# Last expert's outputs by tile, output rows in memory by partition, statistics merged by quarters, root from ScalarE's square root

## The chip, the cores and the metric

The kernel runs on one core of a Trainium2 chip. A core has TensorE (PE, matmuls), VectorE (DVE), ScalarE (ACT), GpSimd (POOL) and SyncE (SP, which here only issues DMAs). They run their own instruction streams and meet at semaphores. The metric is the device time of one launch in microseconds (us): the kernel before takes 470.76 us, the median of 3 runs from 470.67 to 471.91.

## The reference, cut to what matters

```
x: (8, 256, 128); H=16 heads of 64; E=8 experts, F=512, top 2, cap = 2048/8*1.25 = 320 rows each
mod = (silu(c) @ wmod).reshape(8, 6, 1, 128)                # sa, ca, ga, sb, cb, gb
h = layernorm(x) * (1 + ca) + sa
x = x + ga * attention(h)                                    # relative bias, causal softmax, Wp, bp
h = layernorm(x) * (1 + cb) + sb
# the mixture of experts, over all tokens flattened
logits = h @ Wr + br; top 2 experts of each token, softmax of the two -> gate
each expert takes the cap pairs (token, rank) with the highest gate
y = gelu(h[tok] @ W1[e] + b1[e]) @ W2[e] + b2[e]
out = zeros.at[tok].add(y * gate) + h
out = layer_norm(out) * gamma + beta                         # (o - mean) * rsqrt(var + 1e-5)
x = x + gb * out
```

There are 2048 tokens of 128 values, so 16 tiles of 128 tokens. Each expert has CAP = 320 slots, 2560 in all, or 20 tiles of 128 slots; two experts share 5 tiles.

## The kernel before

**Staging.** A start stage folds weights and loads inputs. The attention runs in 37 software-pipelined steps and takes most of the time. Then the router picks experts (a radix search for the 320th gate of each expert), and finds for each slot the token and rank that sit in it. Then come the experts, and after them a final stage: the sum of both ranks' rows, a layer norm over all 16 tiles at once, and the output.

**The slots' rows.** `ye_dram` holds 4096 rows of 128 values, one for each pair of token and rank. In the view `by_token` (lines 384 to 390) the row of token t*128 + p and rank k is 2*(t*128 + p) + k, so the two rows of a token are neighbours (1 KB) and those of the next tile lie 128 KB on. Rank 1's rows are set to zero at the start and rank 0's rows to h after the attention, both by one DMA of SP each. A slot holds `held` = 2*token + rank + 1, read from PSUM as a high part (t) and a low part (2p + k + 1). From it VectorE makes `token_of` (lines 1298 and 1299, for the gathers), `row_of` (1301 and 1302, for the scatters) and `rank_is` (1305 to 1307). Empty slots get a row that is out of bounds, and nothing is written for them.

**The experts.** For each expert e: GpSimd's indirect DMAs gather the rows (line 531, 20 in all, one for each tile of slots), TensorE transposes them (895), multiplies by W1 (904), ScalarE applies Gelu (644), and TensorE multiplies by W2 (`second`, lines 906 to 920). An expert's 320 outputs lie in three parts (`y_tiles`): two tiles of 128 and one of 64 rows. All three go to one PSUM bank (6 or 7, by turns), and `y_ready` is raised once after the last of them. VectorE's `y_out` (1342 to 1351) waits for that, scales the three parts by their gates, adds a base made before (b2 times the gate, and h for rank 0), and raises `y_copied` for each. GpSimd waits for those counts in order and scatters each tile of slots to `ye_dram` (542). TensorE's order of work is first(e), transposes of e+1, second(e-1), so that second(6) and second(7) follow each other at the end.

**The final stage.** SP waits until all 20 scatters have landed and issues four loads of a quarter (4 tiles, 512 KB) each into `y_got` (402). VectorE takes each quarter in turn: add both ranks (1366), `bn_stats` of its 4 tiles (1370). After the last quarter it merges all 16 with `bn_aggr` (1374), and then makes 1/sqrt(var + eps) of a 128x16 tile in 13 dependent steps (`rsqrt_step`, an integer first guess and three Newton steps). Then line 1380 makes -mean*rstd, on which ScalarE waits; ScalarE normalizes 12 tiles (651) and VectorE 4 (1383). VectorE multiplies by gamma*gb and adds the residual quarter by quarter (283, 286), and SP stores each quarter (407).

The order of work on each engine is the order in the code; nothing plans it. Two DMAs of one queue start in order.

Of the kernel before, what the change touches and what calls it, by code (L numbers as in the profile page):

```python
# [5 lines left out]
def adaln_attention_moe_kernel(nc, x, Wq, Wk, Wv, Wp, bp, rel_table, Wr, br, W1, b1, W2, b2,  # L6
# [18 lines left out]
    P = 128  # L25
# [39 lines left out]
    with ctx:  # L65
# [32 lines left out]
        zeros = sb("zeros", [P, C])  # L98

# [28 lines left out]
        held = sb("held", [P, 2, SLOT_TILES])  # L128
# [124 lines left out]
        out_made, st_out = sem("out_made"), sem("st_out")  # L253
        last_norm = sem("last_norm")
# [34 lines left out]
        def y_tiles(e):  # L289

            whole, mid = PAIR // 2, PAIR // 2
            if e % 2 == 0:
                return [(t, 0, P) for t in range(whole)] + [(mid, 0, HALF)]
            return [(mid, HALF, P)] + [(t, 0, P) for t in range(mid + 1, PAIR)]

# [57 lines left out]
        def _(sp):  # L353
# [30 lines left out]
            by_token = ye_dram.rearrange("(t p k) n -> p t k n", p=P, k=2)  # L384
# [165 lines left out]
        def _(act):  # L550
# [96 lines left out]

            for s, (lo, hi) in enumerate(CHUNKS[:ON_ACT]):
# [7 lines left out]
        def _(pe):  # L656
# [251 lines left out]
            def second(e):  # L908
# [4 lines left out]
                for k, (tile, first_row, end_row) in enumerate(y_tiles(e)):  # L913
                    lo = tile * P + first_row - CAP * (e % 2)
                    for f in range(FT):
                        last = mm(banks[first_row:end_row, 6 + e % 2, k * C:(k + 1) * C],  # L916
                                  gT[:, e % 2, f, lo:lo + end_row - first_row], w2_sb[:, e, f, :],
                                  start=f == 0, stop=f == FT - 1)
                last.then_inc(y_ready, 1)
# [11 lines left out]
        def _(dve):  # L931
# [357 lines left out]
            for i in range(2 * NT):  # L1289
# [11 lines left out]
            link(v.tensor_scalar(held[:, 1, :], held[:, 0, :], 0.5, NOWHERE + 1.0, op0=ALU.is_lt, op1=ALU.mult))  # L1301
            v.scalar_tensor_tensor(row_of[:, :], held[:, 0, :], -1.0, held[:, 1, :], op0=ALU.add, op1=ALU.add
                                   ).then_inc(row_made, 1)
# [3 lines left out]
            link(v.tensor_scalar(rank_is[:, :, 0], rank_is[:, :, 1], -1.0, 1.0, op0=ALU.mult, op1=ALU.add))  # L1307
# [34 lines left out]
            def y_out(e):  # L1342
                dve.wait_ge(y_ready, e + 1)
                bank = banks[:, 6 + e % 2, 0:3 * C].rearrange("p (t n) -> p t n", t=3)
                dve.wait_ge(base_made, e + 1)
                for k, (tile, first_row, end_row) in enumerate(y_tiles(e)):
                    at_ = PAIR * (e // 2) + tile
                    v.scalar_tensor_tensor(y_sb[first_row:end_row, e // 2, tile, :], bank[first_row:end_row, k, :],
# [14 lines left out]

            for s, (lo, hi) in enumerate(CHUNKS):
                dve.wait_ge(ld_y[s], 16)
                v.tensor_tensor(hn[:, lo:hi, :], y_got[:, lo:hi, 0, :], y_got[:, lo:hi, 1, :], op=ALU.add
                                ).then_inc(fin_main, 1)
                dve.wait_ge(fin_main, s + 1)
                for t in range(lo, hi):
                    last = v.bn_stats(stats[:, t, :], hn[:, t, :])  # L1370
            last.then_inc(fin_main, 1)
            dve.wait_ge(fin_main, len(CHUNKS) + 1)
            for t in range(NT):
                last = v.bn_aggr(mv[:, t, :], stats[:, t, :])
            last.then_inc(fin_main, 1)
# [42 lines left out]
```

## Time and profile before

| | |
|---|---|
| median of 3 runs | 470.76 us (470.67 to 471.91) |
| the profiled execution's own time | 470.58 us |
| its span | 468.8 us |
| busy: PE, DVE, ACT, POOL | 386.4, 326.1, 267.6, 196.5 us |
| mean granted TensorE clock | 0.929 of full speed |

The span runs from the first to the last instruction or transfer; the rest of the execution's time, 1.78 us, lies around it. Busy shares are means over stages: in the last 30 us of this kernel TensorE does nothing. "Chain of waits" is the chain of work that ended last, followed back from the end.

### The profile page before, as it was taken

Reading aid. Unit: us, or ns where it says so; the run is one execution under the profiler, and the core shown is the slowest. Engines: PE = TensorE matmul, PEld = TensorE weight load, DVE = VectorE, ACT = ScalarE, POOL = GpSimd, SP = SyncE. Lnnn points to the kernel's source line nnn. Section 1 sums busy time; section 2 is a strip of 40 time slices with the busy share of each in tenths; the row PEclk is TensorE's granted clock in tenths of the full one; section 3 lists DMA queues with packets and bytes.
Section 4 is the critical chain, followed back from the end, with each engine's and each line's share of the span. In section 5 each row is a group of like instructions: output and inputs, shape, how many; then the busy total and the mean of one; then the engine's idle time right before and its main releaser. Section 6 shows DMA issues by size and latency. Waiting matters only on the chain.

```text
span 468.8 us, 8001 instructions
## 1 busy us (share of the span) xinstructions
PE 386.4 (82%) x2530; PEld 328.4 (70%) x2531; DVE 326.1 (70%) x1321; ACT 267.6 (57%) x806; POOL 196.5 (42%) x219
## 2 busy tenths in 40 slices
PE   3678999999999999999999999997446748999400
PEld 1667898888887987897898898786345523888300
DVE  3867777778777778778778877865576582566266
ACT  1448887887787877876987887684110001344004
POOL 3039666642633642552544435333200007775500
PEclk9979999999999999999999999999859759999955
DMA  9895000000000000000000000000089005350053
GB/s 197 277 317 120 2 1 1 2 0 2 1 1 1 2 1 1 1 1 1 1 2 0 2 2 0 3 0 2 0 211 324 7 2 45 47 29 21 4 179 89
DMA packets 34297, 22.26 MB, mean 47 GB/s; under 512 B 15528, under 2 KB 31288, under 8 KB 34128
## 3 DMA queue, kind: packets, MB, share of 16 engines
q1 hardware_dynamic: 32016, 19.89, 15.4%
q0 software_dynamic: 1280, 1.67, 3.9%
q8 instruction: 20, 0.33, 0.3%
q10 hardware_dynamic: 960, 0.20, 0.2%
q14 instruction: 21, 0.17, 0.1%
HBM read 17.16 MB, written 5.57 MB: 48 GB/s over the span
## 4 chain that ended last, share of the span: by engine, by line
PE 55%; DVE 21%; ACT 9%; DMA 6%; issue 5%; SPq 2%; POOL 1%; POOLq 0%; ACTq 0%; DVEq 0%
PE banks L805 10%; PE banks L703 8%; PE banks L705 8%; PE banks L704 8%; PE banks L744 6%; PE banks L916 5%; ACT S L580 5%; PE banks L904 4%; ACT pT L593 3%; DVE kT L1075 3%; DMA mod<-mod_dram 2%; PE banks L863 2%; DVE pT L1075 2%; DVE nw L955 2%; DVE S L1070 2%
## 5 line engine op out<-in xcount | busy, mean ns | idle before, releaser
L484 POOL TENSOR_TENSOR S<-S,rowinv 128x512 f32<-128x512 f32 x64 | 93.9, 1469 | 139.2 <-DVE rowinv L1091 139.2
L580 ACT ACTIVATE S<-S,rowmin 128x128 f32<-128x128 f32 (+1 forms) x256 | 113.5, 447 | 43.5 <-DVE rowmin L1070 43.5
L1075 DVE TENSOR_TENSOR pT<-banks,pT 128x512 fp32r<-128x512 f32 x96 | 66.2, 690 | 42.9 <-ACT pT L593 42.9
L1070 DVE CUSTOM_DVE_ANT_0 S<-banks,bias_sb 128x128 f32<-128x128 f32 (+1 forms) x256 | 76.0, 352 | 18.8 <-PE banks L705 18.7
L593 ACT ACTIVATE pT<-banks 128x512 fp32r<-128x512 f32 x96 | 56.2, 586 | 8.5 <-PE banks L744 8.4
L805 PE MATMUL banks<-uT,G 128*128 128x256 f32 x256 | 60.4, 379 | 0.0
L744 PE MATMUL banks<-ident,S 128*128 128x128 f32 x384 | 57.6, 272 | 1.6 <-DVE pT L1075 1.0
L644 ACT ACTIVATE gT<-banks,b_sb 128x320 f32<-128x320 f32 x32 | 16.9, 527 | 68.2 <-PE banks L904 67.9
L805 PEld LDWEIGHTS banks<-uT,G 128*128 128x128 f32 x256 | 46.2, 190 | 5.0
L744 PEld LDWEIGHTS banks<-ident,S 128*128 128x128 f32 x384 | 45.5, 140 | 5.6 <-DVE pT L1075 1.5
L703 PE MATMUL banks<-pT,h_r 128*128 128x512 f32 (+1 forms) x128 | 43.8, 342 | 6.5 <-DVE kT L1075 3.7
L580 ACT ACTIVATION_READ_ACCUMULATOR S<-S,rowmin 128x1 f32 x256 | 49.0, 191 | 0.0
L1075 DVE TENSOR_TENSOR kT<-banks,kT 128x512 fp32r<-128x512 f32 x64 | 43.6, 687 | 3.5 <-ACT kT L622 3.3
L622 ACT ACTIVATE kT<-banks 128x512 fp32r<-128x512 f32 x64 | 38.1, 599 | 13.7 <-PE banks L705 9.7
L703 PE MATMUL banks<-kT,hTq 128*128 128x512 f32 x96 | 41.7, 435 | 2.2 <-DVE rowmin L1070 2.2
L705 PE MATMUL banks<-pT,h_r 128*128 128x512 f32 (+1 forms) x128 | 43.2, 338 | 0.0
L704 PE MATMUL banks<-pT,h_r 128*128 128x512 f32 (+1 forms) x128 | 43.1, 337 | 0.0
L703 PE MATMUL banks<-hTk,A_r 128*128 128x256 f32 x128 | 39.3, 307 | 2.9 <-DVE hTk L1019 2.7
L605 ACT ACTIVATE uT<-banks 128x512 f32<-128x512 f32 x64 | 37.1, 580 | 5.1 <-PE banks L705 5.1
L704 PE MATMUL banks<-kT,hTq 128*128 128x512 f32 x96 | 37.7, 393 | 0.0
L705 PE MATMUL banks<-kT,hTq 128*128 128x512 f32 x96 | 37.7, 393 | 0.0
L704 PE MATMUL banks<-hTk,A_r 128*128 128x256 f32 x128 | 36.4, 284 | 0.0
(216 smaller groups left out, 743.8 us busy)
## 6 DMA issues: line engine op xcount, KB each, us to landing
mod<-mod_dram SPq DMA_DIRECT2D x1, 2304.0 KB, 10.7
bias_sb<-band_dram SPq DMA_DIRECT2D x1, 2048.0 KB, 10.0
w_sb<-in_L_ffn_W_dram SPq DMA_DIRECT2D x1, 2048.0 KB, 13.5
y_got<-ye_dram SPq DMA_DIRECT2D x4, 512.0 KB, 5.5
ye_dram<-zeros SPq DMA_DIRECT2D x1, 1024.0 KB, 15.4
h_dram<-hn SPq DMA_DIRECT2D x1, 1024.0 KB, 6.9
ye_dram<-hn SPq DMA_DIRECT2D x1, 1024.0 KB, 9.3
out_dram<-out_sb SPq DMA_DIRECT2D x4, 256.0 KB, 2.3
```

What stands on the lines that cost most here:

```text
L484: t_(part, part, rowinv[:, r, HG * k:HG * k + HG].unsqueeze(2) .to_broadcast([P, HG, hi - lo]), op=ALU.mult).then_inc(normed, 1)
L580: nc.scalar.activation(part, part, ACT.Exp, scale=-1.0, bias=rowmin[:, r, k:k + 1], accum_out=rowsum[:, r, k:k + 1]).then_inc(expd, 1)
L593: nc.scalar.activation(pT_part(r, HI, k), banks[:, TP[(3 * (at - LAG_T) + k) % 2], :], ACT.Copy).then_inc(t_high, 1)
L605: nc.scalar.activation(uT[:, at % 2, 2 * k:2 * k + 2, :].rearrange("p h t -> p (h t)"), banks[:, KU[k], :], ACT.Copy).then_inc(u_copied, 1)
L622: nc.scalar.activation(kT[:, at % 2, HI, 2 * k:2 * k + 2, :].rearrange("p h t -> p (h t)"), banks[:, KU[k], :], ACT.Copy).then_inc(k_high, 1)
L703: mm(out_, l(HI), r(HI), start=start, stop=False)
L704: mm(out_, l(HI), r(LO), start=False, stop=False)
L705: return mm(out_, l(LO), r(HI), start=False, stop=stop)
L744: last = tr(banks[:, TP[(3 * (at - LAG_T) + k) % 2], q * P:(q + 1) * P], src, ident[:, :])
L805: last = mm(banks[:, OB, 0:T], G[:, HG * g + j, :], uT[:, r, j, :], start=g == 0 and j == 0, stop=g == NHG - 1 and j == HG - 1)
L1070: v.tensor_tensor_reduce(out=dst, in0=src, in1=row, scale=-1.0, scalar=3e38, op0=ALU.add, op1=ALU.min, accum_out=rowmin[:, r, col:col + 1] ...
L1075: return v.tensor_tensor(dst, src, high.bitcast(f32), op=ALU.subtract)
```

## The change

The sum of the edits, in the diff's words:

- `ye_dram` is read as "(p t k) n": the row of token t*128 + p and rank k becomes 32*p + 2*t + k. The four quarters of `y_got` are then read in runs of 4 KB for each partition instead of 1 KB. `row_of` is worked out anew from the low part, the high part and the rank, in five operations after `rank_is`, where there were two before it.
- The last expert's three parts go to banks 7, 0 and 1, each raises `y_ready`, and `y_out` waits for each by itself. For the other experts nothing but the place of the waits changes.
- `bn_aggr` of quarter s-1 stands between the add and the `bn_stats` of quarter s; those of the last quarter follow at the end. `bn_stats` raises a semaphore of its own for each quarter.
- 1/sqrt(var + eps): VectorE makes var + eps, ScalarE its square root, VectorE the reciprocal z and one Newton step z*(1.5 - 0.5*var*z*z). ScalarE computes a root of a column of the identity (`root_of_one`, never read) between the last Gelu and the wait for var.

```diff
--- before.py
+++ after.py
@@ -96,6 +96,7 @@
 
         lg = sb("lg", [P, TPB + NT, E])
         zeros = sb("zeros", [P, C])
+        root_of_one = sb("root_of_one", [P, 1])
 
 
         rt = sb("rt", [P, 11, NT, E])
@@ -125,7 +126,7 @@
         digit = sb("digit", [P, 2, 2 * NT], bf16)
         ggb = sb("ggb", [P, B, C])
         gbb = sb("gbb", [P, B, C])
-        held = sb("held", [P, 2, SLOT_TILES])
+        held = sb("held", [P, 3, SLOT_TILES])
         token_of = sb("token_of", [P, 2, SLOT_TILES], i32)
         row_of = sb("row_of", [P, SLOT_TILES], i32)
         rank_is = sb("rank_is", [P, SLOT_TILES, 2])
@@ -251,6 +252,7 @@
         f_ready, gelu_done = sem("f_ready"), sem("gelu_done")
         y_ready, y_copied = sem("y_ready"), sem("y_copied")
         out_made, st_out = sem("out_made"), sem("st_out")
+        fin_stat, fin_var, fin_root = sem("fin_stat"), sem("fin_var"), sem("fin_root")
         last_norm = sem("last_norm")
 
         block = ctx.enter_context(nc.Block())
@@ -292,6 +294,10 @@
             if e % 2 == 0:
                 return [(t, 0, P) for t in range(whole)] + [(mid, 0, HALF)]
             return [(mid, HALF, P)] + [(t, 0, P) for t in range(mid + 1, PAIR)]
+
+        def y_bank(e, k):
+
+            return banks[:, (7, 0, 1)[k], 0:C] if e == E - 1 else banks[:, 6 + e % 2, k * C:(k + 1) * C]
 
         def flip(ap):
 
@@ -381,7 +387,7 @@
                          ).then_inc(ld_small, 16)
 
             sp.wait_ge(zero_set, 1)
-            by_token = ye_dram.rearrange("(t p k) n -> p t k n", p=P, k=2)
+            by_token = ye_dram.rearrange("(p t k) n -> p t k n", p=P, k=2)
             sp.dma_start(by_token[:, :, 1, :], zeros[:, :].unsqueeze(1).to_broadcast([P, NT, C])).then_inc(st_ye, 16)
 
 
@@ -645,6 +651,9 @@
                                          bias=b1_sb[:, e, f:f + 1]).then_inc(gelu_done, 1)
 
 
+            nc.scalar.activation(root_of_one[:, :], ident[:, 0:1], ACT.Sqrt)
+            act.wait_ge(fin_var, 1)
+            nc.scalar.activation(nwt[:, 2, :], nwt[:, 0, :], ACT.Sqrt).then_inc(fin_root, 1)
             for s, (lo, hi) in enumerate(CHUNKS[:ON_ACT]):
                 act.wait_ge(fin_stats, 1)
                 for t in range(lo, hi):
@@ -913,10 +922,11 @@
                 for k, (tile, first_row, end_row) in enumerate(y_tiles(e)):
                     lo = tile * P + first_row - CAP * (e % 2)
                     for f in range(FT):
-                        last = mm(banks[first_row:end_row, 6 + e % 2, k * C:(k + 1) * C],
+                        last = mm(y_bank(e, k)[first_row:end_row, :],
                                   gT[:, e % 2, f, lo:lo + end_row - first_row], w2_sb[:, e, f, :],
                                   start=f == 0, stop=f == FT - 1)
-                last.then_inc(y_ready, 1)
+                    if e == E - 1 or k == 2:
+                        last.then_inc(y_ready, 1)
             expert_in(0)
             for e in range(E + 1):
                 if e < E:
@@ -1298,13 +1308,20 @@
             link(v.tensor_scalar(token_of[:, 0, :], held[:, 0, :], -1.0, 0.0, op0=ALU.add, op1=ALU.max))
             v.tensor_scalar(token_of[:, 1, :], token_of[:, 0, :], 1, None, op0=ALU.logical_shift_right
                             ).then_inc(token_made, 1)
-            link(v.tensor_scalar(held[:, 1, :], held[:, 0, :], 0.5, NOWHERE + 1.0, op0=ALU.is_lt, op1=ALU.mult))
-            v.scalar_tensor_tensor(row_of[:, :], held[:, 0, :], -1.0, held[:, 1, :], op0=ALU.add, op1=ALU.add
-                                   ).then_inc(row_made, 1)
             dve.wait_ge(token_made, 1)
             link(v.tensor_scalar(rank_i[:, :], token_of[:, 0, :], 1, None, op0=ALU.bitwise_and))
             link(v.tensor_copy(rank_is[:, :, 1], rank_i[:, :]))
-            link(v.tensor_scalar(rank_is[:, :, 0], rank_is[:, :, 1], -1.0, 1.0, op0=ALU.mult, op1=ALU.add))
+            link.first(v.tensor_scalar(rank_is[:, :, 0], rank_is[:, :, 1], -1.0, 1.0, op0=ALU.mult, op1=ALU.add))
+
+
+
+            link.first(v.tensor_scalar(held[:, 2, :], held[:, 0, :], 0.5, NOWHERE + float(NT), op0=ALU.is_lt, op1=ALU.mult))
+            link(v.tensor_scalar(held[:, 1, :], held[:, 1, :], float(NT), -float(NT), op0=ALU.mult, op1=ALU.add))
+            link(v.scalar_tensor_tensor(held[:, 1, :], high, 2.0, held[:, 1, :], op0=ALU.mult, op1=ALU.add))
+            link(v.scalar_tensor_tensor(held[:, 1, :], rank_is[:, :, 1], 1.0 - NT, held[:, 1, :],
+                                        op0=ALU.mult, op1=ALU.add))
+            v.tensor_tensor(row_of[:, :], held[:, 1, :], held[:, 2, :], op=ALU.add).then_inc(row_made, 1)
+            dve.wait_ge(row_made, 1)
 
 
             def tiles_of(e):
@@ -1340,12 +1357,11 @@
                 last.then_inc(base_made, 1)
 
             def y_out(e):
-                dve.wait_ge(y_ready, e + 1)
-                bank = banks[:, 6 + e % 2, 0:3 * C].rearrange("p (t n) -> p t n", t=3)
                 dve.wait_ge(base_made, e + 1)
                 for k, (tile, first_row, end_row) in enumerate(y_tiles(e)):
+                    dve.wait_ge(y_ready, e + 1 + (k if e == E - 1 else 0))
                     at_ = PAIR * (e // 2) + tile
-                    v.scalar_tensor_tensor(y_sb[first_row:end_row, e // 2, tile, :], bank[first_row:end_row, k, :],
+                    v.scalar_tensor_tensor(y_sb[first_row:end_row, e // 2, tile, :], y_bank(e, k)[first_row:end_row, :],
                                            gate_of[first_row:end_row, at_:at_ + 1],
                                            y_base[first_row:end_row, e % 2, k, :], op0=ALU.mult, op1=ALU.add
                                            ).then_inc(y_copied, 1)
@@ -1361,22 +1377,38 @@
                     y_bases(e + 1)
 
 
+            def merged(s):
+                dve.wait_ge(fin_stat, s + 1)
+                for t in range(*CHUNKS[s]):
+                    last = v.bn_aggr(mv[:, t, :], stats[:, t, :])
+                return last
+
             for s, (lo, hi) in enumerate(CHUNKS):
                 dve.wait_ge(ld_y[s], 16)
                 v.tensor_tensor(hn[:, lo:hi, :], y_got[:, lo:hi, 0, :], y_got[:, lo:hi, 1, :], op=ALU.add
                                 ).then_inc(fin_main, 1)
+                if s >= 1:
+                    merged(s - 1)
                 dve.wait_ge(fin_main, s + 1)
                 for t in range(lo, hi):
                     last = v.bn_stats(stats[:, t, :], hn[:, t, :])
-            last.then_inc(fin_main, 1)
+                last.then_inc(fin_stat, 1)
+            merged(len(CHUNKS) - 1).then_inc(fin_main, 1)
             dve.wait_ge(fin_main, len(CHUNKS) + 1)
-            for t in range(NT):
-                last = v.bn_aggr(mv[:, t, :], stats[:, t, :])
-            last.then_inc(fin_main, 1)
-            dve.wait_ge(fin_main, len(CHUNKS) + 2)
-            for j in range(RSQRT_STEPS):
-                rsqrt_step(j, rstd[:, :], nwt[:, 1, :], nwt[:, 2, :], nwt[:, 0, :], mv[:, :, 1]).then_inc(fin_chain, 1)
-                dve.wait_ge(fin_chain, j + 1)
+
+            var, z, a = nwt[:, 0, :], nwt[:, 1, :], nwt[:, 2, :]
+            v.tensor_scalar(var, mv[:, :, 1], EPS, None, op0=ALU.add).then_inc(fin_var, 1)
+            dve.wait_ge(fin_root, 1)
+            v.reciprocal(z, a).then_inc(fin_chain, 1)
+            dve.wait_ge(fin_chain, 1)
+            v.tensor_tensor(a, z, z, op=ALU.mult).then_inc(fin_chain, 1)
+            dve.wait_ge(fin_chain, 2)
+            v.tensor_tensor(a, a, var, op=ALU.mult).then_inc(fin_chain, 1)
+            dve.wait_ge(fin_chain, 3)
+            v.tensor_scalar(a, a, -0.5, 1.5, op0=ALU.mult, op1=ALU.add).then_inc(fin_chain, 1)
+            dve.wait_ge(fin_chain, 4)
+            v.tensor_tensor(rstd[:, :], z, a, op=ALU.mult).then_inc(fin_chain, 1)
+            dve.wait_ge(fin_chain, 5)
             v.scalar_tensor_tensor(rv[:, SPARE, :], mv[:, :, 0], -1.0, rstd[:, :], op0=ALU.mult, op1=ALU.mult
                                    ).then_inc(fin_stats, 1)
             for t in range(*CHUNKS[ON_ACT]):
```

## Rows read from the trace of the kernel before

**Rows 1.** Part 4 of the page: the chain of waits by engine.

```profile
PE 55%; DVE 21%; ACT 9%; DMA 6%; issue 5%; SPq 2%; POOL 1%; POOLq 0%; ACTq 0%; DVEq 0%
```

**Rows 2.** Chain of waits in order of time, from 433 us: start, us, what.

```profile
433.48 5.29 PE banks L916 x48
439.19 0.62 DVE y_sb L1348 x2
...
442.60 2.12 DMA ye_dram<-y_sb,row_of
444.73 3.90 DMA y_got<-ye_dram
448.65 0.70 DVE hn L1366
...
465.39 0.69 DVE out_sb L286
```

**Rows 3.** Timeline, the last two experts: start, us, engine, operation, [idle before <-releaser].

```profile
436.32 0.86 DVE L1348 SCALAR_TENSOR_TENSOR y_sb<-banks,gate_of,y_base 128x128 f32<-128x128 f32 x3 [1.71 <-PE banks L916]
...
437.44 0.98 POOL L542 DMA_INDIRECT ye_dram<-y_sb,row_of  x1 [1.31 <-DVE y_sb L1348]
...
438.80 1.00 DVE L1348 SCALAR_TENSOR_TENSOR y_sb<-banks,gate_of,y_base 64x128 f32<-64x128 f32 x3 [1.62 <-PE banks L916]
440.02 0.98 POOL L542 DMA_INDIRECT ye_dram<-y_sb,row_of  x1 [0.31 <-DVE y_sb L1348]
...
442.60 0.98 POOL L542 DMA_INDIRECT ye_dram<-y_sb,row_of  x1 [0.30 <-issue]
```

**Rows 4.** Timeline of VectorE, final stage.

```profile
450.17 0.68 DVE L1366 TENSOR_TENSOR hn<-y_got 128x512 f32<-128x512 f32 x1
450.88 0.87 DVE L1370 BATCH_NORM_STATS2 stats<-hn 128x6 f32<-128x128 f32 x4
...
454.78 1.17 DVE L1374 BATCH_NORM_AGGREGATE mv<-stats 128x2 f32<-128x6 f32 x16
455.98 0.17 DVE L943 TENSOR_SCALAR nwt<-mv 128x16 f32<-128x16 f32 x1
...
458.69 0.17 DVE L1380 SCALAR_TENSOR_TENSOR rv<-mv,rstd 128x16 f32<-128x16 f32 x1
```

**Rows 5.** Timeline, router stage.

```profile
347.26 0.17 DVE L1210 TENSOR_TENSOR rv<-rv 128x16 f32<-128x16 f32 x1
...
347.47 0.22 ACT L637 ACTIVATE rv<-rv 128x16 f32<-128x16 f32 x1 [14.31 <-DVE rv L1210]
...
347.70 1.28 ACT L644 ACT_TABLE_LOAD   x1
347.72 0.17 DVE L1212 TENSOR_SCALAR rv<-rv 128x16 f32<-128x16 f32 x1 [0.28 <-ACT rv L637]
347.93 0.25 DVE L1213 RECIPROCAL rv<-rv 128x16 f32<-128x16 f32 x1
```

**Rows 6.** DMA issues: kind x count, KB each, median us from issue to landing.

```profile
mod<-mod_dram SPq DMA_DIRECT2D x1, 768.0 KB, 4.1
...
out_dram<-out_sb SPq DMA_DIRECT2D x4, 256.0 KB, 2.3
...
h_dram<-gate_row SPq DMA_DIRECT2D x1, 16.0 KB, 17.6
```

**Rows 7.** Busy time by windows: PE, PEld, DVE, ACT, POOL, PEclk, DMA share, GB/s.

```profile
447.00:448.00 1.00, 0.00 (x0) 0.00 (x0) 0.00 (x0) 0.00 (x0) 0.00 (x0) 0.50 1.07 378
...
451.00:452.00 1.00, 0.00 (x0) 0.00 (x0) 1.00 (x5) 0.00 (x0) 0.00 (x0) 0.50 1.08 345
```

**Rows 8.** Tile y_got: time from issue to landing of its four loads.

```profile
DMA to landing us min/median/max: 3.9/5.5/6.8
```

**Rows 9.** Timeline: VectorE before the experts, ScalarE before the last normalization.

```profile
394.73 0.56 DVE L1316 COPY xeT<-banks 128x384 f32<-128x384 f32 x1 [8.21 <-PE banks L895]
...
458.90 4.72 ACT L651 ACTIVATE hn<-hn,rv,rstd 128x128 f32<-128x128 f32 x12 [24.86 <-DVE rv L1380]
```

## The prediction

> **What bounds the kernel now.** I read the chain of waits by engine first. Over the whole span TensorE has 55% of it [rows 1], but the edits leave TensorE's work as it is, so what counts is the end of the chain, in order of time [rows 2]. The reader is to see there that TensorE's last link is the block of 48 W2 matmuls from 433.48 us, and that behind it stand, one after another with no cover: VectorE's last outputs, GpSimd's last scatter (442.60, 2.12 to its landing), the first load of `y_got` (444.73, 3.90), and then VectorE nearly alone to the end. From 444.73 on each microsecond saved or added counts in full.
>
> Then the timeline of the last two experts [rows 3]. The scatters start at 437.44, 440.02 and 442.60: the first, third and fifth of one pair of experts, so four steps in 5.16 us or 1.29 each, of which 0.98 is the instruction and 0.30 issue. GpSimd runs without a gap in them. The third is the first that needs the last expert, and it starts exactly where the rhythm puts it.
>
> Then VectorE in the final stage [rows 4]. A quarter costs 1.50 (adds at 448.65 [rows 2] and 450.17, and `bn_stats` from 450.88 for 0.87). The merge takes 1.17 from 454.78, and the 13 steps of the root run from 455.98 to 458.69, 2.71 or 0.208 each. ScalarE sits idle for 24.86 us before its normalization [rows 9]. Do the loads or VectorE set the pace of the quarters? The loads take 3.9 for the first to 6.8 us for the last [rows 8] at 378, later 345 GB/s [rows 7]; a quarter of 524 KB at 345 to 378 GB/s is 1.39 to 1.52 us, so they arrive about as fast as VectorE's 1.50. VectorE never stops after the first, but it has hardly any slack.
>
> **The change part by part**, against the profiled execution's 470.58 us (a span of 468.8 and 1.78 around it).
>
> *The root.* Removed: 2.71 us between the start of var + eps and that of line 1380 [rows 4]. Added: var + eps on VectorE, a root of 128x16 on ScalarE, a reciprocal, and four dependent small operations. The trace has this very pattern in the router: a small VectorE operation at 347.26, ScalarE's 128x16 function at 347.47 (0.22 long), VectorE again at 347.72, so 0.46 from start to start; the reciprocal at 347.93 takes 0.25 [rows 5], and with the 0.03 of a wait it is 0.28. That ScalarE function is an exponential and not a root; I take the same time. Four steps of 0.208 are 0.83. Sum 0.46 + 0.28 + 0.83 = 1.57, saved 1.14. Bounds: at best both crossings and the root cost one ordinary VectorE step (saved 1.4); at worst a table load of 1.28 [rows 5] comes before the root, on the path (0.14 lost).
>
> Where the table load goes: in the router it starts at 347.70, right behind the exponential, although the Gelu that it is for came 47 us later; it waits for nothing [rows 5]. `root_of_one` puts the load of the root's table behind the last Gelu, into ScalarE's idle 24.86 us [rows 9], so I take nothing. If the normalization needed another load behind the root, it would run beside the 0.28 + 0.83 + 0.17 = 1.28 of VectorE's steps up to the end of line 1380, and cost about nothing too.
>
> The Trainium skill (ScalarE: Activation LUTs, What ACT_TABLE_LOAD costs) speaks against a root here: each switch to another set is a load and a drain, about 2.66 us together, and exp and sqrt are in different sets. By this trace the load alone is 1.28. The same page (Table sets: the hidden batching unit) says that the identity is in every set, and by that rule line 651 needs no load.
>
> *Statistics by quarters.* The merges are the same 16 operations, so moving 12 of them saves nothing by itself, as VectorE has no gaps. What it does is to stand between an add and the `bn_stats` that waits for it. The add of 450.17 takes 0.68 and `bn_stats` starts at 450.88, 0.71 later [rows 4]. Without a dependence operations overlap: `bn_stats` runs to 451.75, and the next add starts at 450.17 + 1.50 = 451.67, 0.08 before that. So a wait costs some 0.08 + 0.03 = 0.11 us, and three of four quarters lose it: 0.3 saved. Bounds: 0, if the loads set the pace, and 0.4. A quarter then takes 1.50 + 4 x 1.17/16 - 0.11 = 1.68 us, more than the loads' 1.39 to 1.52, so VectorE stays the bound.
>
> *Rows by partition.* Each quarter of `y_got` is read in 128 runs of 4 KB, not 512 of 1 KB. No row shows 4 KB runs alone. Nearest is the first load of `mod` (6 KB runs): 768 KB in 4.1 us [rows 6]. A third less data, 262 KB at 378 GB/s [rows 7], is 0.69 us less: 3.4. Against 3.9 for the first quarter this saves 0.5. From the other side: a store of 256 KB lands in 2.3 [rows 6], and 0.69 for the other 256 KB makes 3.0, saved 0.9. The other end is nothing saved. I take 0.5, as the nearest row is a load with large runs. The later quarters needn't come faster: VectorE would ask for the last one at 448.15 + 1.50 + 2 x 1.68 = 453.0, and it lands by then.
>
> The Trainium skill (DMA: Bandwidth & Descriptors, Anatomy of one DMA) gives 2.0 us and bytes over 436 GB/s, so 3.2 for a quarter whatever its runs; the trace's 3.9 with 1 KB runs disagrees, and the sum by the page would be 0.2 lower than mine.
>
> The new addresses cost five small VectorE operations in place of two, 3 x 0.21 = 0.6 us more, ahead of the experts, where VectorE waits 8.21 us for the first rows [rows 9]: nothing, as `token_made` is raised before them, and with it GpSimd's gathers; without that cover, 0.6. `row_made` is late by the same, but its only waiter, GpSimd's scatters, comes behind 20 gathers. The zero and h rows are written with the same 512-byte pieces; should their order in memory matter, the h rows still have the whole router stage ahead of the experts, and even the small store issued behind them on the same queue, which the gathers do wait for, lands 17.6 us after its issue [rows 6]: nothing.
>
> *Last expert by tile.* The last expert is half of the block of 5.29 us [rows 2], 2.65, and two of its three parts come after the first, so that one is ready 1.8 us sooner. But the scatters are in GpSimd's rhythm, the third starts at 440.02, and the last at 442.60 follows from the first at 437.44, which hangs on the expert before [rows 3]. So nothing. Only if GpSimd had waited for the last expert would it gain; at 440.02 the profile names VectorE with an idle of 0.31 against 0.30 for issue alone, so 0.01. The three waits for each expert on VectorE are met already and lie under TensorE.
>
> *Sum.* 1.14 + 0.3 + 0.5 = 1.94 us. 470.58 - 1.94 = 468.64. The median of the runs lies 0.18 above the profiled execution, so 468.8 us.
>
> **The rivals.**
> 1. *The runs don't matter.* The first quarter lands after 3.9 as before, because what it costs is the start of a load (1 KB runs reach 378 GB/s within it [rows 7]). Then 1.44 is saved: 469.3. For it: the steady rate with 1 KB runs is high already; against it: 768 KB in 4.1 us.
> 2. *A table load on the path.* The root, or its way back, costs 1.28 more: 0.66 saved, 470.1. For it: ScalarE's function changes twice here; against it: the loads start early [rows 5].
> 3. *Slower: the loads become the bound.* In the new layout partitions lie 16 KB apart and all 16 DMA engines may step through memory in the same places. If the rate falls, VectorE waits for each quarter. The last quarter must land 0.7 + 0.3 + 0.9 + 0.3 = 2.2 us before the merge ends; that end is at 455.95 now, and the root saves 1.14, so the kernel gets slower if the fourth lands after 454.9. It lands at about 453.0 (issued at some 446.2, with 6.8 [rows 8]), and the four take about 6.1 us of transfer (2.1 MB at 345); with 1.9 more, at a rate below 2.1 MB / 8.0 us = 262 GB/s, it decides. At half of 345 the transfer takes 6.1 more and the time is 470.58 + 6.1 - 1.9 = 474.8. The Trainium skill (DMA: Bandwidth & Descriptors, Latency and other measured facts) warns of such pitches, though from 512 KB on; before, tiles lay 128 KB apart. No row shows a 16 KB pitch.
> 4. *The last expert by tile does shorten the scatters.* If the third scatter was held by VectorE by up to 0.3 us and the landings overlap better, 0.3 more: 468.5.
> 5. *Something earlier moves.* The tensors after the two new or larger ones sit elsewhere in memory, and the first 440 us shift by some tenths, either way; or the change does nothing: 470.8.
>
> **How the numbers follow.** A measurement of this kernel tells a change from none at about 0.3%, 1.41 us, so against the median of 470.76 faster is below 469.35 and slower above 472.17. Chances: my forecast 0.60, rival 1 0.17, rival 2 0.07, rival 3 0.05, rival 4 0.05, rival 5 0.06. Faster: 0.60, rival 4's 0.05, and half of rival 1's as it sits on the bound, with a little of rival 5: 0.75. Slower: rival 3 and a little of 5: 0.06. Same: 0.19. The range: with all the best ends (1.4 + 0.4 + 0.9 = 2.7) it would be 468.1; rival 1 with the rest somewhat worse is 469.8. So 468.0 to 469.9, which leaves out rivals 2, 3 and the worse half of 5.
>
> **What would show it.** The root: from the start of var + eps to that of the line that makes -mean*rstd 1.57 us instead of 2.71, and a table load right behind the last Gelu. The quarters: the add to `bn_stats` distance filled by merges, 1.68 a quarter. The load: the first quarter's landing at 3.4. The tiles: scatters still 1.29 apart, the last landing where it was. I am wrong if VectorE shows idle time before the second, third or fourth add, if a table load stands behind the wait for var, or if the last scatter starts elsewhere than 5.16 us after the first of its pair.

## The result and the profile after

The changed kernel takes 469.31 us (median of 22 runs, 468.29 to 471.57) against 470.76 (22 runs). The ratio is 0.9971, with a 95% interval of 0.9959 to 0.9984: 1.37 us less, between 0.75 and 1.93. Forecast were 468.8 us and 1.94 less. (A slip in the text ahead of the prediction: the attention has 41 steps, not 37. Nothing rests on it.)

The steps that got shorter all lie behind the last Gelu. First the timeline of the changed kernel's last two experts, which answers to [rows 3]:

```profile
434.53 5.44 PE L925 MATMUL banks<-w_sb,gT 128*128 128x128 f32 x48
435.27 1.28 ACT L654 ACT_TABLE_LOAD   x1
437.60 1.25 DVE L1364 SCALAR_TENSOR_TENSOR y_sb<-banks,gate_of,y_base 128x128 f32<-128x128 f32 x4 [1.72 <-PE banks L925]
438.72 0.98 POOL L548 DMA_INDIRECT ye_dram<-y_sb,row_of  x1 [1.32 <-DVE y_sb L1364]
440.01 0.98 POOL L548 DMA_INDIRECT ye_dram<-y_sb,row_of  x1 [0.30 <-issue]
441.30 0.98 POOL L548 DMA_INDIRECT ye_dram<-y_sb,row_of  x1 [0.30 <-issue]
...
443.87 0.98 POOL L548 DMA_INDIRECT ye_dram<-y_sb,row_of  x1 [0.30 <-issue]
```

VectorE's first entry now holds four parts and not three: the last expert's first part is done at 438.85, 4.3 us behind the start of the matmul block. Before it was 5.8 behind (438.80 and a third of 1.00, against 433.3), so it comes 1.5 us sooner, where the prediction had 1.8. Yet the scatters keep their rhythm: 438.72 to 443.87 is 5.15 us, against the 5.16 from 437.44 to 442.60 before. The third of the pair is the one at 441.30, and the profile names only issue in front of it.

Then the timeline of VectorE and ScalarE in the final stage, which answers to [rows 4] and [rows 5]:

```profile
446.00 1.76 SPq L408 DMA_DIRECT2D y_got<-ye_dram  x4
449.75 0.69 DVE L1388 TENSOR_TENSOR hn<-y_got 128x512 f32<-128x512 f32 x1 [9.39 <-DMA y_got<-ye_dram]
450.47 0.87 DVE L1394 BATCH_NORM_STATS2 stats<-hn 128x6 f32<-128x128 f32 x4
451.26 0.67 DVE L1388 TENSOR_TENSOR hn<-y_got 128x512 f32<-128x512 f32 x1
451.86 0.37 DVE L1383 BATCH_NORM_AGGREGATE mv<-stats 128x2 f32<-128x6 f32 x4
452.14 0.84 DVE L1394 BATCH_NORM_STATS2 stats<-hn 128x6 f32<-128x128 f32 x4
452.90 0.69 DVE L1388 TENSOR_TENSOR hn<-y_got 128x512 f32<-128x512 f32 x1
...
456.72 0.17 DVE L1400 TENSOR_SCALAR nwt<-mv 128x16 f32<-128x16 f32 x1
456.93 0.21 ACT L656 ACTIVATE nwt<-nwt 128x16 f32<-128x16 f32 x1 [20.16 <-DVE nwt L1400]
457.17 0.25 DVE L1402 RECIPROCAL nwt<-nwt 128x16 f32<-128x16 f32 x1 [0.28 <-ACT nwt L656]
...
458.29 0.17 DVE L1412 SCALAR_TENSOR_TENSOR rv<-mv,rstd 128x16 f32<-128x16 f32 x1
```

| from, to | before | after | saved |
|---|---|---|---|
| first load's issue to VectorE's first add | 3.92 | 3.75 | 0.17 |
| first add to var + eps | 7.33 | 6.97 | 0.36 |
| var + eps to -mean*rstd | 2.71 | 1.57 | 1.14 |
| together | 13.96 | 12.29 | 1.67 |

A merge now stands where `bn_stats` waited for the add (451.86), and a quarter takes 1.64 us (451.26 to 452.90). The table load runs at 435.27, right behind the last Gelu. From -mean*rstd on, the two profiles are alike.

The two profiled executions differ by 0.43 us only, 470.58 and 470.15, as this execution of the changed kernel reached the first load 1.27 us later (446.00 against 444.73). Of these, 0.68 are there already at the router, where ScalarE's exponential starts at 348.15 against 347.47 [rows 5]. Among the profiles of all the kernels below, which run the same instructions up to there, it lies between 347.05 and 347.96. Another 0.53 come between the router and the experts' first rows (395.94 against 394.73). The new row addresses are worked out in that stretch, but they don't lengthen it: from the exponential to the first rows it takes 47.21 us in layout_only, a run below that has them, and 47.26 before. So times are compared over many runs below, and steps within the last stage by the profile.

### The profile page after: what moved, and what is told of

The parts are those of the page before. It is cut to its first block, busy times and chain, and to the rows that moved or that the text cites. A ratio compares the mean times of both kernels' runs of the same rounds, so it can differ in the third digit from the quotient of the medians.

```text
span 468.4 us, 8001 instructions
## 1 busy us (share of the span) xinstructions
PE 385.8 (82%) x2531; PEld 327.3 (70%) x2531; DVE 325.2 (69%) x1317; ACT 269.0 (57%) x809; POOL 196.1 (42%) x219
## 3 DMA queue, kind: packets, MB, share of 16 engines
q0 software_dynamic: 1280, 1.67, 4.0%
## 4 chain that ended last, share of the span: by engine, by line
PE 57%; DVE 22%; ACT 10%; issue 5%; DMA 4%; SPq 1%; POOL 1%; POOLq 0%; ACTq 0%; DVEq 0%
PE banks L814 10%; PE banks L712 9%; PE banks L714 8%; PE banks L713 8%; PE banks L753 6%; ACT S L586 4%; PE banks L925 4%; PE banks L913 4%; ACT pT L599 3%; DVE kT L1085 3%; DMA xr<-in_L_attn_x_dram 2%; PE banks L872 2%; DVE S L1080 2%; DVE pT L1085 2%; DVE nw L965 2%
## 5 line engine op out<-in xcount | busy, mean ns | idle before, releaser
L712 PE MATMUL banks<-hTk,A_r 128*128 128x256 f32 x128 | 39.8, 311 | 2.6 <-DVE hTk L1029 2.5
L713 PE MATMUL banks<-hTk,A_r 128*128 128x256 f32 x128 | 36.9, 288 | 0.0
```

The lines of the kernel that those rows point to most:

```text
L712: mm(out_, l(HI), r(HI), start=start, stop=False)
L713: mm(out_, l(HI), r(LO), start=False, stop=False)
```

## The experiments

Each run is timed against the kernel before on the same chip. The table gives the ratio with its interval and, from the profile, the first quarter's (or first step's) landing and the time from the first load's issue to var + eps. Before it is 11.25 us, in the changed kernel 10.72.

| run | ratio | 95% | first lands | issue to var + eps |
|---|---|---|---|---|
| root_only | 0.9970 | 0.9953 to 0.9987 | 3.9 | 11.28 |
| merge_only | 0.9994 | 0.9978 to 1.0011 | 3.9 | 10.90 |
| layout_only | 0.9999 | 0.9983 to 1.0015 | 3.7 | 11.00 |
| tiles_only | 0.9987 | 0.9970 to 1.0004 | 3.9 | 11.28 |
| no_dummy | 0.9954 | 0.9937 to 0.9971 | 3.4 | 10.80 |
| two_by_part | 0.9944 | 0.9922 to 0.9967 | 3.8 | 10.80 |
| three_by_part | 0.9932 | 0.9906 to 0.9957 | 3.6 | 10.57 |
| small_first_loads | 0.9984 | 0.9969 to 0.9999 | 3.0 | 10.91 |
| best_parts | 0.9931 | 0.9909 to 0.9952 | 3.6 | 10.59 |
| best_parts_6_loads | 0.9961 | 0.9945 to 0.9976 | 2.8 | 12.45 |
| best_parts_8_loads | 0.9964 | 0.9946 to 0.9983 | 2.9 | 11.95 |
| two_queues | 0.9950 | 0.9934 to 0.9965 | 4.8 | 11.77 |

"First lands" is the time from the first load's issue until its data is there for VectorE.

**One edit alone, four runs.** The first takes the root:

```diff
-            for j in range(RSQRT_STEPS):
-                rsqrt_step(j, ...).then_inc(fin_chain, 1)
+            v.tensor_scalar(var, mv[:, :, 1], EPS, None, op0=ALU.add).then_inc(fin_var, 1)
...
```

> The kernel before with ScalarE's root and one Newton step alone. Theory (the root gives most of the change): from the start of var + eps to that of the line that makes -mean*rstd 1.57 us, as in the changed kernel, and 2.71 before; table load right behind the last Gelu; time about 1.1 us less than the kernel before. Rival (the gain of the change came from the quarters and the loads): the time moves by less than 0.5 us.

Timeline of root_only, whole core:

```profile
433.39 1.28 ACT L650 ACT_TABLE_LOAD   x1
...
455.34 0.17 DVE L1383 TENSOR_SCALAR nwt<-mv 128x16 f32<-128x16 f32 x1
...
456.92 0.17 DVE L1395 SCALAR_TENSOR_TENSOR rv<-mv,rstd 128x16 f32<-128x16 f32 x1
```

1.58 us there instead of 2.71, and a ratio of 0.9970, 1.4 us less: the root by itself is clear of no change, and most of what the change brings.

The second takes the merges:

```diff
+                if s >= 1:
+                    merged(s - 1)
```

> The kernel before with the merges of the statistics moved between add and bn_stats alone. Theory (they cover three waits of some 0.11 us each): from the first add to var + eps 6.97 us as in the changed kernel, 7.33 before; time 0.3 to 0.4 us less. Rival (with 1 KB runs the loads are only just ahead of VectorE, so they set the pace): 7.2 to 7.33 us and idle time before an add.

From the first add to var + eps it takes 6.97 us (449.06 to 456.03 in its timeline), as the theory said. VectorE had no idle time before an add, with 1 KB runs either. The timing can't tell 0.36 us from none (0.9994).

The third takes the rows by partition:

```diff
-            by_token = ye_dram.rearrange("(t p k) n -> p t k n", p=P, k=2)
+            by_token = ye_dram.rearrange("(p t k) n -> p t k n", p=P, k=2)
```

> The kernel before with the rows of the outputs by partition alone (4 KB runs). Theory (a load's first quarter costs mostly its start, and the runs matter little): the first quarter lands 3.7 us after its issue against 3.9, time 0.2 us less or not to be told from none. Rival (my forecast: 3.4 us, the changed kernel's 3.72 being one bad execution): 3.4 and 0.5 us less.

The first quarter lands after 3.7 us, as in the changed kernel, and not after 3.4. Its ratio, 0.9999, can't tell 0.25 us from none.

The fourth takes the last expert by part:

```diff
-                last.then_inc(y_ready, 1)
+                    if e == E - 1 or k == 2:
+                        last.then_inc(y_ready, 1)
```

> The kernel before with the last expert's outputs by part alone. Theory (GpSimd's rhythm of 1.29 us from the first scatter of the pair sets the end): the last scatter starts 5.16 us after the first of its pair as before, although VectorE has the last expert's first part some 1.6 us sooner; no change of the time. Rival (the third scatter was held by VectorE): the last scatter comes earlier after the first of its pair, 0.1 to 0.3 us less.

Timeline of tiles_only:

```profile
436.51 1.25 DVE L1352 SCALAR_TENSOR_TENSOR y_sb<-banks,gate_of,y_base 128x128 f32<-128x128 f32 x4 [1.72 <-PE banks L920]
437.63 0.98 POOL L546 DMA_INDIRECT ye_dram<-y_sb,row_of  x1 [1.32 <-DVE y_sb L1352]
...
440.20 0.98 POOL L546 DMA_INDIRECT ye_dram<-y_sb,row_of  x1 [0.30 <-issue]
...
442.78 0.98 POOL L546 DMA_INDIRECT ye_dram<-y_sb,row_of  x1 [0.30 <-issue]
```

442.78 - 437.63 = 5.15 us, as in the changed kernel and 0.01 from the 5.16 before: nothing is won. The interval of 0.9987 holds 1, though by itself it would not rule out the rival's 0.1 to 0.3 us; the scatters' starts do.

**Is the extra root needed?** The edit takes out `nc.scalar.activation(root_of_one[:, :], ident[:, 0:1], ACT.Sqrt)`.

> The changed kernel without root_of_one, the root of the identity's column behind the last Gelu. Theory (a table load waits for nothing, as the one before the first Gelu of the kernel before, which runs 47 us ahead of it): the load still runs right behind the last Gelu, and from var + eps to the line that makes -mean*rstd it stays 1.57 us. Rival (the load comes behind the wait for var, on the path): 2.85 us there and 1.28 us more in all.

Timeline of no_dummy:

```profile
434.44 1.28 ACT L655 ACT_TABLE_LOAD   x1
...
445.19 1.76 SPq L408 DMA_DIRECT2D y_got<-ye_dram  x4
448.64 0.69 DVE L1387 TENSOR_TENSOR hn<-y_got 128x512 f32<-128x512 f32 x1 [9.11 <-DMA y_got<-ye_dram]
...
450.53 0.69 DVE L1387 TENSOR_TENSOR hn<-y_got 128x512 f32<-128x512 f32 x1 [0.29 <-DMA y_got<-ye_dram]
...
455.99 0.17 DVE L1399 TENSOR_SCALAR nwt<-mv 128x16 f32<-128x16 f32 x1
456.19 0.21 ACT L655 ACTIVATE nwt<-nwt 128x16 f32<-128x16 f32 x1 [20.47 <-DVE nwt L1399]
...
457.56 0.18 DVE L1411 SCALAR_TENSOR_TENSOR rv<-mv,rstd 128x16 f32<-128x16 f32 x1
```

The load still runs right behind the last Gelu and 1.57 us stay 1.57. The ratio, 0.9954, is no worse than the changed kernel's 0.9971. `root_of_one` gains nothing. The run also shows something it was not made for. Here the first quarter landed after 3.4 us, just what I had forecast, and VectorE then sat idle for 0.29 us before the second add. That add starts 5.34 us behind the first issue, and the whole is 10.80 us, no better than the changed kernel's 10.72 with a first landing of 3.7.

**What holds the scatters back.** If GpSimd's rhythm starts with the pair's first scatter, the expert to hurry is the last but one. Parts of experts 6 and 7 in banks of their own:

```diff
+        PLACES = {6: (6, 0, 1), 7: (7, 2, 3)}
...
-                    if e == E - 1 or k == 2:
+                    if raises(e, k):
```

> The changed kernel with the outputs of the last two experts by part: expert 6 in banks 6, 0, 1 and expert 7 in 7, 2, 3, each part raising its semaphore. Theory (the last pair's scatters are held back by their first one, which waits for all of expert 6, and not by expert 7): expert 6's first part comes 1.6 us sooner, GpSimd starts the pair as soon as it is through with the pair before, 1.30 instead of 2.30 us behind the last scatter's start; 1.0 us less. Rival (the scatters are held back by the last expert): no change.

> The same with expert 5 too, whose first part goes to bank 7 and raises its semaphore, the other two to bank 0; expert 6 in banks 6, 1, 1. Theory: the third scatter of the pair before starts up to 1.6 us sooner as well, so the rhythm of the last pair starts when expert 6's first part is there; 1.6 us less than the changed kernel, 0.6 less than with two. Rival (the scatters of the last pair are then held by expert 7's last part): the last scatter starts 1.1 us behind VectorE's last output and not in the rhythm, and less than 1.3 us is gained.

Its edit is `PLACES = {5: (7, 0, 0), 6: (6, 1, 1), 7: (7, 2, 3)}`. Timeline of two_by_part, the last two scatters of the pair before, VectorE's last output, and the first and last scatter of the last pair:

```profile
434.33 1.06 POOL L563 DMA_INDIRECT ye_dram<-y_sb,row_of  x1 [0.30 <-issue]
...
435.69 0.98 POOL L563 DMA_INDIRECT ye_dram<-y_sb,row_of  x1 [0.31 <-DVE y_sb L1379]
...
436.98 0.98 POOL L563 DMA_INDIRECT ye_dram<-y_sb,row_of  x1 [0.30 <-issue]
...
439.28 0.35 DVE L1379 SCALAR_TENSOR_TENSOR y_sb<-banks,gate_of,y_base 128x128 f32<-128x128 f32 x1 [0.54 <-PE banks L940]
...
442.13 0.98 POOL L563 DMA_INDIRECT ye_dram<-y_sb,row_of  x1 [0.30 <-issue]
```

435.69 is the pair before's fifth scatter, and 436.98, the last pair's first, follows it after 1.29 us; in the changed kernel it was 2.30. From the end of the last Gelu to the last scatter's start it is 7.6 us against 8.6 (443.87 less 435.25). The ratio, 0.9944, lies below the changed kernel's 0.9971, but the two intervals overlap: it is the scatters that show the 1.0 us.

The last expert by part, worth nothing alone, is needed for this. A pair's third scatter is the first that needs the last expert. Where GpSimd has to wait for VectorE, the scatter starts 1.12 us behind the start of the first output (436.32 to 437.44 before [rows 3], 437.60 to 438.72 in the changed kernel). Before, VectorE began with the whole of the last expert at 438.80, so the third scatter could not have started ahead of 439.92, and it started at 440.02: an earlier first scatter alone would have gained 0.1 us at most. In two_by_part, with expert 7 whole, VectorE would begin with it at 439.28, behind the last matmul, so the third scatter would start at 440.40 and the last two steps of 1.29 later, at 442.98 and not 442.13. By this estimate 0.85 of the 1.0 us would be lost. No run has expert 6 by part and expert 7 whole.

Timeline of three_by_part:

```profile
436.59 0.98 POOL L563 DMA_INDIRECT ye_dram<-y_sb,row_of  x1 [0.84 <-DVE y_sb L1379]
...
438.43 0.98 POOL L563 DMA_INDIRECT ye_dram<-y_sb,row_of  x1 [0.86 <-DVE y_sb L1379]
```

From the last Gelu's end to the last scatter's start it is 7.26 us, so 1.36 saved and not 1.6. The second scatter waits 0.86 us, as two parts of expert 6 share a bank and a signal. The next run mends that:

```diff
+        PLACES = {5: (7, 0, 0), 6: (6, 1, 0), 7: (7, 2, 3)}
...
+                if e == 6:
+                    pe.wait_ge(y_copied, 18)
```

> The changed kernel with experts 5, 6 and 7 by part as in the run before, but all three parts of expert 6 by themselves: banks 6, 1 and 0, the last after expert 5's outputs have been read. Theory (in the run before the second scatter of the last pair waited 0.86 us for the second part of expert 6, which was raised only with the third): it now follows the first after 1.29 us, the last scatter comes 0.5 us sooner, 1.9 us in all before the changed kernel's; 0.5 us less than the run before, 467.6. Rival (expert 7's parts hold the last ones then): 0.2 us less at most.

Timeline of best_parts:

```profile
434.32 1.28 ACT L669 ACT_TABLE_LOAD   x1
...
435.86 0.98 POOL L563 DMA_INDIRECT ye_dram<-y_sb,row_of  x1 [0.85 <-DVE y_sb L1381]
437.14 0.98 POOL L563 DMA_INDIRECT ye_dram<-y_sb,row_of  x1 [0.30 <-DVE y_sb L1381]
...
441.01 0.98 POOL L563 DMA_INDIRECT ye_dram<-y_sb,row_of  x1 [0.30 <-issue]
```

The second scatter now follows the first after 1.28 us. It is 6.7 us from Gelu to last scatter, 1.9 less than in the changed kernel, as expected. What holds the pair now is again its first scatter, for which GpSimd sits idle 0.85 us. The last expert by part is needed here too: with expert 7 whole, VectorE would begin with it at 439.05, and by the same estimate the last scatter would start at 439.05 + 1.12 + 2.58 = 442.75 and not 441.01, so 1.7 of the 1.9 us would be lost. Its ratio is 0.9931 (0.9909 to 0.9952), or 3.2 us less than before; the changed kernel's interval begins at 0.9959, above the end of this one, so best_parts beats both. The median, 468.07, came 0.5 above my 467.6, and the time alone doesn't tell it from three_by_part.

**What sets the pace of the loads.**

```diff
+    LOADS = ((0, 2), (2, 4), (4, 8), (8, 12), (12, 16))
...
-            for s, (lo, hi) in enumerate(CHUNKS):
+            for s, (lo, hi) in enumerate(LOADS):
                 sp.dma_start(y_got[:, lo:hi, :, :], by_token[:, lo:hi, :, :]).then_inc(ld_y[s], 16)
```

> The changed kernel with y_got loaded, added and given statistics in steps of 2, 2, 4, 4, 4 tiles and not 4, 4, 4, 4. Theory (a load costs a start that doesn't depend on its size, and 0.69 us for 262 KB at 378 GB/s): the first lands after 3.0 us and not 3.7; VectorE starts 0.7 us sooner and gives back some 0.1 for the fifth step; 0.5 us less. Rival (the slow ramp of the first microsecond sets the landing whatever the size): it lands after 3.5 us or more, 0.1 us less or nothing.

Timeline of small_first_loads:

```profile
444.72 2.24 SPq L409 DMA_DIRECT2D y_got<-ye_dram  x5
447.71 0.42 DVE L1389 TENSOR_TENSOR hn<-y_got 128x256 f32<-128x256 f32 x1 [8.65 <-DMA y_got<-ye_dram]
...
450.21 0.69 DVE L1389 TENSOR_TENSOR hn<-y_got 128x512 f32<-128x512 f32 x1 [0.65 <-DMA y_got<-ye_dram]
```

The first step lands after 3.0 us, to the tenth what a fixed start and bytes by the rate give. But the forecast gain isn't there: VectorE idles 0.65 us before the third step, whose data is there 5.49 us behind the first issue. The start came sooner and the sum is 10.91 us, 0.19 more than with quarters. The landing was sized right, and what it is worth was not.

> The same with y_got in steps of 2, 2, 2, 2, 4, 4 tiles. Theory (VectorE has to wait for the first half of the data whatever comes first: the first 8 tiles have landed 5.3 us after the first issue with either layout and with either first step; finer steps let it work on the tiles between 2 and 8 as they land): from the first issue to var + eps 10.3 to 10.5 us, against 10.6 to 10.8 with four steps and 10.91 with 2, 2, 4, 4, 4; 0.3 us less. Rival (each step costs VectorE more than it saves): 10.8 or more.

> The same in eight steps of 2 tiles. Theory as for six steps, 10.2 to 10.5 us from the first issue to var + eps. Rival (eight issues of 0.43 us and eight merges of waits on VectorE cost more): 10.8 us or more.

Their edits, on top of best_parts, are `LOADS` of (0, 2), (2, 4), (4, 6), (6, 8), (8, 12), (12, 16) and of eight steps of 2. Both fail: 12.45 and 11.95 us. Timeline of best_parts_6_loads:

```profile
442.75 2.72 SPq L424 DMA_DIRECT2D y_got<-ye_dram  x6
...
449.85 0.42 DVE L1406 TENSOR_TENSOR hn<-y_got 128x256 f32<-128x256 f32 x1 [1.24 <-DMA y_got<-ye_dram]
...
451.51 0.69 DVE L1406 TENSOR_TENSOR hn<-y_got 128x512 f32<-128x512 f32 x1 [0.70 <-DMA y_got<-ye_dram]
```

Its window of the fifth microsecond behind the first issue, with the columns of [rows 7]:

```profile
446.75:447.75 1.00, 0.00 (x0) 0.00 (x0) 0.95 (x6) 0.00 (x0) 0.00 (x0) 0.50 0.74 203
```

Eight tiles are there only 7.1 us behind the first issue, where the quarters have them by 5.3, and while data is there each step costs VectorE little (two tiles in 0.85 to 0.87 us against 1.64 for four). So the theory fell, and the rival's figure came for another reason than its own: the finer loads themselves are late. With six loads all of the data is there 10.0 us behind the first issue, with eight after 9.8, and with the four of best_parts after 7.7. In the fifth microsecond six loads move 203 GB/s and eight 219, against 361 in best_parts. Why is open. A load of two tiles also has runs of 2 KB and not 4, so these runs change the length of the runs together with the number of loads; but in the kernel before loads with 1 KB runs move 344 to 385 GB/s from the third microsecond to the seventh, so short runs alone don't explain it.

The last run asks whether the issues or the moved bytes set the landings:

```diff
+            act.wait_ge(y_sent, 16 * PAIR * E // 2)
+            for s, (lo, hi) in tuple(enumerate(CHUNKS))[1::2]:
+                act.dma_start(y_got[:, lo:hi, :, :], rows_by_token[:, lo:hi, :, :]).then_inc(ld_y[s], 16)
```

> best_parts (experts 5, 6 and 7 by part, four loads of a quarter) with the second and the fourth quarter's load issued from ScalarE's queue, beside SP's first and third. It asks whether the loads' landings follow from the issues, 0.37 to 0.48 us apart on one queue, or from what the DMA engines move. Theory (what they move): the first two quarters share the engines and land together at about 4.9 us, where the second lands now, the first 1.3 us later than now; from the first issue to var + eps 11.5 us or more and 0.9 us more in all. Rival (the issues): the first lands at 3.6 as now, the second at 4.7 or sooner, 10.6 us or less and no loss.

Timeline of two_queues:

```profile
443.60 0.81 SPq L423 DMA_DIRECT2D y_got<-ye_dram  x2
443.61 0.83 ACTq L673 DMA_DIRECT2D y_got<-ye_dram  x2
448.42 0.69 DVE L1409 TENSOR_TENSOR hn<-y_got 128x512 f32<-128x512 f32 x1 [8.56 <-DMA y_got<-ye_dram]
```

The first quarter lands after 4.8 us, 1.2 later than on one queue, and the second after 5.0, where it was 5.1 in best_parts; the whole takes 11.77 us: the theory. Issued together, the two quarters land together, as they would if they share the engines. The second queue costs 1.2 us by the profile (the ratio, 0.9950 against best_parts' 0.9931, points the same way, with intervals that overlap), and two issues 0.37 us apart on one queue aren't what holds the second quarter.

## Why the prediction was right, and where its sum was off

The measured 469.31 lies in the range of 468.0 to 469.9, and the sign and the place of the gain were right. But the time doesn't single out my forecast. The 1.94 us lie just outside the measured 0.75 to 1.93; rival 1 (0.17), by which the longer runs don't matter, gave 469.3, nearer than my 468.8, and the range holds both. That 469.31 is below the bound for faster, 469.35, is luck. The profiles tell more, by the steps of the forecast:

- *The root*, 1.14 forecast: 2.71 to 1.57 in the profile, 1.14. The router's row of the same crossing priced it to the hundredth, and root_only shows it alone (1.58 us left). Rival 2 (a table load on the path) is dead, with and without the extra root.
- *Statistics by quarters*, 0.3 forecast: 0.36 in both profiles that have it. A quarter takes 1.64 and not 1.68 us.
- *Last expert by tile*, nothing forecast: nothing in the scatters, in the changed kernel and alone. Rival 4 is dead as put: in tiles_only the 0.30 of idle before the third scatter is issue alone. What was forecast as the cause (the first scatter of the pair hangs on the expert before) is shown by two_by_part, which hurries that expert and gains 1.0 us. What the prediction left out is how near the second limit stood: the last expert's outputs would have let the third scatter start 0.1 us before the rhythm did, and no more.
- *New addresses*, nothing forecast: VectorE still idles 8.04 us before the experts' first rows (8.03 in layout_only), and from the router to these rows it takes layout_only no longer than the kernel before.
- *Rows by partition*, 0.5 forecast. This is the term that was mis-sized: 0.17 from issue to first add in the changed kernel. In the six profiles with 4 KB quarters on one queue the first lands after 3.4 to 3.8 us, mean 3.6; in the four with 1 KB after 3.9. With the merges in place, the time from issue to var + eps is 10.90 with 1 KB and 10.57 to 10.80 with 4 KB. So the layout is worth 0.1 to 0.3 us by the profiles, and by its own timing (0.9999) not more than 0.8.

Two things failed in that term. The first is the landing itself: `mod`'s first load with 6 KB runs was too good a neighbour by 0.2 us. Windows counted from the first issue, which answer to [rows 7], show what longer runs do. The kernel before, second and third microsecond behind its issue at 444.73:

```profile
445.73:446.73 1.00, 0.00 (x0) 0.00 (x0) 0.00 (x0) 0.00 (x0) 0.00 (x0) 0.50 0.35 74
446.73:447.73 1.00, 0.00 (x0) 0.00 (x0) 0.00 (x0) 0.00 (x0) 0.00 (x0) 0.50 1.02 355
```

The changed kernel, second to fourth behind its issue at 446.00:

```profile
447.00:448.00 1.00, 0.00 (x0) 0.00 (x0) 0.00 (x0) 0.00 (x0) 0.00 (x0) 0.50 0.90 221
448.00:449.00 1.00, 0.00 (x0) 0.00 (x0) 0.00 (x0) 0.00 (x0) 0.00 (x0) 0.50 0.94 365
449.00:450.00 1.00, 0.00 (x0) 0.00 (x0) 0.25 (x1) 0.00 (x0) 0.00 (x0) 0.50 1.27 410
```

The second microsecond moves 221 GB/s and not 74 (168 to 238 in all six profiles with 4 KB quarters, 74 to 76 in the four with 1 KB). From the third to the seventh the mean is 365 against 358 (362 to 379 in the other five): the steady rate changes little, as it was high already, which rival 1 had for it. After three microseconds 602 KB have been moved (16 in the first), more than the first quarter's 524, against 429 before, and still the quarter lands only 0.17 us sooner. A part of what was moved must belong to the second quarter, issued 0.37 later, whose landing comes 0.4 us sooner (5.0 us behind the first issue against 5.4). How the engines divide their work between the two no view shows.

The 3.2 us that the prediction worked out from the Trainium skill (DMA: Bandwidth & Descriptors, Anatomy of one DMA) were not reached either: 3.4 to 3.8. The section gives its fit for DMAs that GpSimd issues, and these are issued by SP.

The second thing is the sentence "The later quarters needn't come faster". The prediction tested it on the last quarter alone. The second quarter is the tight one: it lands 4.9 to 5.3 us behind the first issue with 4 KB runs (in the changed kernel issued 0.37 later and 4.6 to landing), 5.4 with 1 KB, and with a first landing of 3.4 VectorE asks for it at 4.9. no_dummy drew that landing and gave 0.29 back, in idle time before the second add, which the prediction had named as a sign of being wrong; small_first_loads drew 3.0 and gave back 0.65. So a part of the 0.5 would have turned into a wait for the second quarter even if the first had come as forecast.

With 0.2 in that term's place the sum is 1.7, and the profiles' last stage shows 1.67, inside the measured 0.75 to 1.93. Whether the 0.3 between that and the measured 1.37 is anything can't be told at this width. Rival 3 (a rate below 262 GB/s in the new layout) didn't come: 365 and 410 in the windows above, and the last quarter landed 8.1 us behind the first issue, before VectorE asked for it. Rival 5 (something earlier moves by some tenths) stays open: from the end of the last Gelu to the first load it is 10.69 us before and 10.75 after, but up to the router alone the profiles differ by as much as 1.1 us among themselves.

## What to carry to other kernels

In a queue of equal steps that feed a serial engine (here scatters of 1.29 us), hurry what the first step waits for, and then look at once for the next step that waits for something of its own. The last expert by part brought nothing alone, and the two before it 1.9 us on top of it; without it, by the estimates above, most of that would have been lost. When loads and an engine run at nearly the same pace, test an earlier first landing against each later one, the second above all. A dependent chain of small operations is priced well by counting steps and finding the same crossing between engines elsewhere in the trace.

## What the runs showed of the hardware that I had not expected

A table load didn't wait for the semaphore wait ahead of its function: it ran at 434.44 us, 21.8 before the root, without any other function to draw it forward. The Trainium skill (ScalarE: Activation LUTs, What ACT_TABLE_LOAD costs) gives about 2.66 us for a switch; here only the load's 1.28 showed, and none of it on the path: in the changed kernel the root of the identity's column starts at 436.57, 0.02 us behind the load's end. More and smaller loads on one queue made the data as a whole late (8 tiles after 7.1 us and all 16 after 10.0 with six loads, after 5.1 and 7.7 with the four of best_parts), and the same four loads on two queues put the first 1.2 us later.
